# First not layer with the rows as stationary operand, and rows gathered in halves

**Trace summary.** The page is one execution under the profiler, slowest core; times in us unless marked ns, Lnnn a source line. Parts: engine busy times, 40 slices in busy tenths (PEclk is TensorE's granted clock), DMA queues, the critical chain, the costliest instruction groups (busy, mean ns, idle before and its releaser), DMA issues.

```text
span 171.7 us, 2702 instructions; the slowest of 8 cores (168.6 to 171.7 us)
## 1 busy us (share of the span) xinstructions
PE 164.9 (96%) x1043; PEld 149.5 (87%) x1043; DVE 118.1 (69%) x155; ACT 99.2 (58%) x123; POOL 26.7 (16%) x21
## 2 busy tenths in 40 slices
PE   6987999999999999999999999999999999999983
PEld 5766999998888889999998888899999988888982
DVE  3372496775667875875464999985884379999721
ACT  2251686746836547445547978755433398777620
POOL 2500088300300403541513000000000000000000
PEclk9997899999999999999999999999999999999999
DMA  4899999999999997654778999999998764998000
GB/s 53 253 252 294 257 324 298 312 315 312 331 256 312 330 328 233 172 201 122 203 142 268 176 348 297 315 320 361 328 318 260 226 219 151 253 266 325 9 0 0
DMA packets 12867, 41.81 MB, mean 243 GB/s; under 512 B 2591, under 2 KB 2719, under 8 KB 12854
## 3 DMA queue, kind: packets, MB, share of 16 engines
q1 hardware_dynamic: 10550, 37.44, 69.5%
q0 software_dynamic: 2304, 4.20, 11.2%
HBM read 45.82 MB, written 0.00 MB: 267 GB/s over the span
## 4 chain that ended last, share of the span: by engine, by line
PE 90%; DMA 5%; issue 1%; DVE 1%; POOL 1%; ACT 0%; POOLq 0%; DVEq 0%
PE acc_ps L471 14%; PE acc_ps L473 14%; PE acc_ps L472 14%; PE acc_ps L391 13%; PE acc_ps L390 13%; PE acc_ps L389 13%; PE fill_ps L353 5%; DMA rows<-tables,lists 4%; DMA num_sb<-numbers 1%; PE acc_ps L359 1%; POOL rows L308 1%; PE acc_ps L386 1%; PE acc_ps L465 1%; PE acc_ps L387 0%; PE acc_ps L407 0%
## 5 line engine op out<-in xcount | busy, mean ns | idle before, releaser
L675 DVE TENSOR_TENSOR wsp<-wraw,wsp 128x1024 fp32r<-128x1024 f32 x69 | 82.8, 1223 | 28.7 <-ACT wsp L489 25.3
L489 ACT ACTIVATE wsp<-wraw 128x1024 fp32r<-128x1024 f32 x69 | 72.2, 1060 | 38.6 <-PE acc_ps L391 16.7
L389 PE MATMUL acc_ps<-X,wsp 128*128 128x256 f32 x188 | 54.1, 288 | 0.0
L391 PE MATMUL acc_ps<-X,wsp 128*128 128x256 f32 x188 | 53.3, 284 | 0.0
L390 PE MATMUL acc_ps<-X,wsp 128*128 128x256 f32 x188 | 53.3, 284 | 0.0
L471 PE MATMUL acc_ps<-wsp,X 128*128 128x512 f32 (+1 forms) x114 | 43.4, 380 | 0.0
L473 PE MATMUL acc_ps<-wsp,X 128*128 128x512 f32 (+1 forms) x114 | 42.6, 373 | 0.0
L472 PE MATMUL acc_ps<-wsp,X 128*128 128x512 f32 (+1 forms) x114 | 42.5, 373 | 0.0
L389 PEld LDWEIGHTS acc_ps<-X,wsp 128*128 128x128 f32 x188 | 36.3, 193 | 0.1
L390 PEld LDWEIGHTS acc_ps<-X,wsp 128*128 128x128 f32 x188 | 36.2, 192 | 0.1
L391 PEld LDWEIGHTS acc_ps<-X,wsp 128*128 128x128 f32 x188 | 36.1, 192 | 0.0
(11 more groups left out here) (76 smaller groups left out, 66.1 us busy)
## 6 DMA issues: line engine op xcount, KB each, us to landing
wraw<-units SPq DMA_DIRECT2D x69, 512.0 KB, 9.1
late<-late_bias SPq DMA_DIRECT2D x1, 640.0 KB, 17.2
pair<-dense SPq DMA_DIRECT2D x1, 324.0 KB
staged<-bias_rows SPq DMA_DIRECT2D x1, 141.1 KB
rows<-tables,lists POOLq DMA_INDIRECT x8, 11.6
rem<-tables,lists POOLq DMA_INDIRECT x8, 5.8
ident<-ident_in SPq DMA_DIRECT2D x1, 72.0 KB
num_sb<-numbers SPq DMA_DIRECT2D x1, 48.0 KB, 2.5
```

Of the source, the lines that this page charges most:

```text
L389: pe.matmul(out, w[:, 0, :], x[:, :, 0, :], start=first, stop=False)
L391: mm = pe.matmul(out, w[:, 1, :], x[:, :, 0, :], start=False, stop=last)
L489: act.activation(wsp[:, u % SPLIT, 0, :], wraw[:, u % RAW, :], ACT.Copy).then_inc(w_hi, 1)
L675: dve.tensor_tensor(wsp[:, u % SPLIT, 1, :], wraw[:, u % RAW, :], wsp[:, u % SPLIT, 0, :].bitcast(f32), ALU.subtract).then_inc(w_split, 1)
```

**Timings so far.**

| what | value |
|---|---|
| time, 3 runs | 172.86 us (172.78 to 173.01) |
| profiled execution | 173.53 us, span 171.7 us (core 3; cores 168.6 to 171.7) |
| granted TensorE clock of core 3, whole span | 0.990 of full |
| busy: PE, DVE, ACT, POOL | 164.9, 118.1, 99.2, 26.7 us |
| DMA | 41.81 MB, mean 243 GB/s |
| warm-ups (28) start; first transposition of a row | 1.59 us; 11.03 us |
| TensorE's waits for others, whole span | 1.6 us (memset), 1.4 us (row gather), 0.6 us (ScalarE's copy of a row block), 0.4 us (staged) |

**Computes.**

```python
e = stack([tbl_f[ids[:, f]] for f in range(8)], axis=1)        # 1024 x 8 x 1024, fp32
x_not = e[:, [2, 3], :]
t = tanh(relu(x_not @ Wn1 + bn1) @ Wn2 + bn2)                   # n1, n2: 1024 x 1024 weights
iv = e.at[:, [2, 3], :].set(t)
def pair_fuse(pairs, W1, b1, W2, b2):
    v = concatenate([iv[:, pairs[:, 0]], iv[:, pairs[:, 1]]], axis=-1)
    return relu(v @ W1 + b1) @ W2 + b2
z = (pair_fuse([[0, 1], [2, 3]], Wa1, ba1, Wa2, ba2).sum(1)
     + pair_fuse([[4, 5]], Wo1, bo1, Wo2, bo2).sum(1) + unpaired fields) / count
h = relu(concatenate([z, dense_ctx], 1) @ W_top1 + b_top1)
y = relu(h @ W_top2 + b_top2) @ W_top3
```

**Modification.** n1 leaves the turned form: the transposed rows are stationary, 512 weight columns move, VectorE adds the bias (a new load that writes it to all 128 partitions, 512 KB, in the queue behind unit 3), and its results are transposed by four fills with relu. The two not rows are gathered as four halves of 512 columns. Units 0 and 1 are first multiplied with row 0 alone, then with row 1; the first sum opens with its high products. Of the row transpositions four stand before the first product. 24 warm-ups stand before the transpositions and 2 behind them, in place of 28 before. Units 2 and 3 are split at other points of the two engines' order, and the small bias rows are loaded behind unit 5 instead of 3.

```diff
-EARLY = {(0, 3): 2, (1, 1): 3}
+EARLY = {(0, 0): 2, (0, 1): 3}
-TURNED = ("n1", "a1")
+TURNED = ("a1",)
-BIAS_AT = 1
+BIAS_AT = 2
-WARM_UPS = 28
+WARM_UPS, MORE_WARM_UPS = 24, 2
+ROWS_FIRST = [(0, (0,)), (1, (0,)), (0, (1,)), (1, (1,)), (2, (0, 1)), (3, (0, 1))]
 FILLS = (
-    [Fill(-1, -1, "row", 0, 0), Fill(-1, -1, "row", 0, FB), Fill(-1, -1, "row", 1, 0, blocks=2)]
-    + [Fill(0, 0, "row", 1, 2, blocks=2), Fill(0, 2, "row", 1, FB)]
+    [Fill(-1, -1, "row", 0, 0, blocks=2), Fill(-1, -1, "row", 0, 2, blocks=2)]
+    + [Fill(0, 0, "row", 1, 0), Fill(0, 1, "row", 0, FB), Fill(1, 1, "row", 1, FB)]
+    + [from_stage("relu", AT["n1", 1], 1, X_HID[0], 0, "n1", 0), from_stage("relu", AT["n1", 1] + 1, 0, X_HID[1], 0, "n1", 1)]
+    + [from_stage("relu", AT["n2", 0], 0, X_HID[0], 1, "n1", 0), from_stage("relu", AT["n2", 0], 1, X_HID[1], 1, "n1", 1)]
...
 def splits_after(unit):
-    n1_end = AT["n2", 0] - 1
-    first = {0: [], 1: list(range(4, SPLIT + 2)), n1_end - 1: [], n1_end: [n1_end + SPLIT - 1, n1_end + SPLIT]}
+    first = {0: [], 1: list(range(4, SPLIT + 2))}
...
         @block.sync
-            sp.wait_ge(row_in[0], 16)
+            sp.wait_ge(half_in[0][1], 16)
             for u in range(2, RAW):
                 load(u)
                 if u == 3:
+                    sp.dma_start(late[:, 0:H], first_bias.to_broadcast([P, H])).then_inc(first_bias_in, 16)
+                if u == 5:
                     sp.dma_start(bias_raw, bias_rows).then_inc(bias_in, 16)
...
         @block.gpsimd
-            for s in range(NOTS):
-                gather(rows[:, s, :], tables, L_NOT + s, row_in[s])
+            half_rows = tables.rearrange("r (h c) -> (r h) c", h=2)
+            for c in range(2):
+                pool.wait_ge(lists_ready, c + 1)
+                for s in range(NOTS):
+                    gather(rows[:, s, c * COLS:(c + 1) * COLS], half_rows, L_NOT + c * NOTS + s, half_in[c][s])
...
         @block.tensor
+            def open_sum(ps, unit):
+                slot = unit.slots[0]
+                pe.wait_ge(fill_hi, 1)
+                for d in range(unit.chunks):
+                    for part in range(2):
+                        pe.matmul(ps, X[:, slot, unit.k0 + d, 0, :], wsp[:, 0, part, d * COLS:(d + 1) * COLS],
+                                  start=d == 0 and part == 0, stop=False)
+                pe.wait_ge(fill_lo, 1)
+                for d in range(unit.chunks):
+                    pe.matmul(ps, X[:, slot, unit.k0 + d, 1, :], wsp[:, 0, 0, d * COLS:(d + 1) * COLS],
+                              start=False, stop=False)
...
             for n, f in fills_at(-1):
                 fill(n, f)
+            warm_up(fill_ps[3], MORE_WARM_UPS)
...
-                for j, unit in enumerate(stage_units):
-                    u = FIRST_UNIT[i] + j
+                order = ROWS_FIRST if i == 0 else [(j, range(len(x.slots))) for j, x in enumerate(stage_units)]
+                for j, sums in order:
+                    unit, u = stage_units[j], FIRST_UNIT[i] + j
...
-                    parts = 0
-                    for r, slot in zip(unit.results, unit.slots):
+                    parts = sums[0]
+                    for r, slot in [(unit.results[m], unit.slots[m]) for m in sums]:
+                        if (u, r) == (0, 0):
+                            open_sum(bank(i, r)[:, :], unit)
+                            begun[r] = True
+                            for n, f in fills_at(u, parts):
+                                fill(n, f)
+                            continue
...
         @block.vector
-                dve.tensor_copy(lists[:, L_NOT:L_PAIR], slot_row[:, 0:NOTS]).then_inc(lists_ready, 1)
+                for c in range(2):
+                    dve.tensor_scalar(lists[:, L_NOT + c * NOTS:L_NOT + (c + 1) * NOTS], slot_row[:, 0:NOTS],
+                                      2.0, float(c), ALU.mult, ALU.add).then_inc(lists_ready, 1)
...
+                elif name == "n1":
+                    dve.wait_ge(first_bias_in, 16)
+                    dve.wait_ge(bias_split, 1)
+                    add = late[:, half]
...
                 for i, r in WHOLE.get(u, ()):
-                    if STAGES[i][0] in ("o1", "z"):
+                    if STAGES[i][0] in ("n1", "o1", "z"):
                         read_result(u, i, r)
```

More of the change, by code:

```diff
@@ L22 @@
 SLOTS = NOTS + 2 * ANDS + 2 * ORS
-L_NOT, L_PAIR, L_REST, L_FROM = 0, NOTS, SLOTS, SLOTS + F
+L_NOT, L_PAIR, L_REST, L_FROM = 0, 2 * NOTS, NOTS + SLOTS, NOTS + SLOTS + F
 LISTS = L_FROM + SLOTS
@@ L161, in read_by_act @@
 def read_by_act(stage):
-    return STAGES[stage][0] in TURNED + ("n2", "t1")
+    return STAGES[stage][0] in ("n2", "a1", "t1")
 def read_count(stage, result):
@@ L171, in turned_for, with tower @@
 def turned_for(name, slot, k):
-    if name == "n2":
-        return k // 2 + 1
     if name == "z" and slot == X_AND:
-        return KC // 2 + k // FB + 1
+        return k // FB + 1
     return None
-def tower(nc, tables, units, bias_rows, late_bias, dense, numbers, ident_in, y_dram):
+def tower(nc, tables, units, bias_rows, first_bias, late_bias, dense, numbers, ident_in, y_dram):
     f32, f32r, i32 = mybir.dt.float32, mybir.dt.float32r, mybir.dt.int32
@@ L231, in tower @@
         bias_in, late_in, dense_in = sem("bias_in"), sem("late_in"), sem("dense_in")
+        first_bias_in = sem("first_bias_in")
         raw_in = [sem(f"raw_in{s}") for s in range(RAW)]
@@ L238, in tower @@
         cleared = sem("cleared")
-        row_in = [sem(f"row_in{s}") for s in range(SLOTS)]
+        half_in = [[sem(f"half_in{c}{s}") for s in range(NOTS)] for c in range(2)]
+        row_in = {s: sem(f"row_in{s}") for s in range(NOTS, SLOTS)}
         rem_in, rem_steps = sem("rem_in"), sem("rem_steps")
@@ L254, in wait_read, with turned_views @@
             engine.wait_ge(act_read if read_by_act(i) else dve_read, read_count(i, r))
[L256 to L263, removed]
+        def turned_views(i):
+            c = STAGES[i][1]
             kept = pair[:, :, :].rearrange("p r (t f x) -> p (r t) f x", t=2, f=ANDS)[:, :, 0, :]
@@ L294, in _ @@
                 if u == LATE_AT:
+                    sp.wait_ge(dve_read, 2 * NOTS)
                     sp.dma_start(late[:, :], late_bias.to_broadcast([P, LATE_COLS])).then_inc(late_in, 16)
@@ L313, in _ @@
             pool.memset(rem[:, :], 0.0).then_inc(cleared, 1)
-            pool.wait_ge(lists_ready, 1)
-            for s in range(NOTS):
-                gather(rows[:, s, :], tables, L_NOT + s, row_in[s])
-            pool.wait_ge(lists_ready, 2)
+            half_rows = tables.rearrange("r (h c) -> (r h) c", h=2)
[3 more added lines that the diff above has]
+                    gather(rows[:, s, c * COLS:(c + 1) * COLS], half_rows, L_NOT + c * NOTS + s, half_in[c][s])
+            pool.wait_ge(lists_ready, 3)
             pool.wait_ge(w_hi, PAIRS_FROM + 1)
@@ L322, in _ @@
                 gather(rows[:, s, :], tables, L_PAIR + s - NOTS, row_in[s])
-            pool.wait_ge(lists_ready, 3)
+            pool.wait_ge(lists_ready, 4)
             pool.wait_ge(w_hi, UNPAIRED_FROM + 1)
@@ L342, in fill @@
                 if f.kind == "row":
-                    pe.wait_ge(row_in[f.slot], 16)
+                    pe.wait_ge(half_in[f.k0 // FB][f.slot], 16)
                 elif f.kind == "field":
@@ L377, in turned_products @@
                             if t == 0 and n is not None:
-                                pe.wait_ge(fill_hi if u == 0 and d == 0 else fill_lo, n + 1)
+                                pe.wait_ge(fill_lo, n + 1)
                         out = bank(i, t // 2)[:, t % 2 * 2 * P:(t % 2 + 1) * 2 * P]
@@ L384, in turned_products @@
                         last = j == len(STAGES[i][2]) - 1 and d == unit.chunks - 1 and t % 2 == 1
[L385 to L388, removed]
                         pe.matmul(out, w[:, 0, :], x[:, :, 0, :], start=first, stop=False)
@@ L510, in read_turned @@
                 act.wait_ge(unit_done, u + 1)
[L511 to L518, removed]
+                if c:
+                    act.wait_ge(turned_lo, c)
+                kept = pair[:, r, :]
                 for t in range(2):
@@ L523, in read_turned @@
                 ins.then_inc(act_read, 1)
[L524 to L528, removed]
             def split_pairs(i):
                 act.wait_ge(and_ready, STAGES[i][1] + 1)
-                values, hi, _ = turned_views(i, 1)
+                values, hi, _ = turned_views(i)
                 act.activation(hi, values, ACT.Copy).then_inc(turned_hi, 1)
@@ L553, in _ @@
                 for i, r in WHOLE.get(u, ()):
-                    if STAGES[i][0] == "n1":
-                        read_turned(u, i, r)
                     if STAGES[i][0] == "n2":
@@ L651, in unpaired_rows @@
             def unpaired_rows():
-                dve.wait_ge(lists_ready, 2)
+                dve.wait_ge(lists_ready, 3)
                 add_up(tmp[:, :], is_fld[:, NOTS:SLOTS, :].rearrange("p s f -> p f s"), ALU.max)
```

(13 more changed lines are left out.)

**Effect.** Slower: a run takes 6.3% more time than it did.

The changed kernel takes 184.24 us (median of 10 runs, 183.45 to 186.03). Against the kernel before on the same chips the ratio is 1.0628, 95% interval 1.0579 to 1.0677: 6.3% slower, about 11 us, where 170.1 us was forecast.

A forecast was written before the change was run, and what follows sets the result against it. TensorE was taken to set the time. The second layer's first weights product 4.0 us earlier, less 0.9 for fills and 0.3 for short waits, gave 172.9 - 2.8 = 170.1 us, range 168.7 to 172.6.

The forecast's parts named there:

- The first product at 11.4 us, 3.1 us earlier: Start of TensorE's products: row 0's first half gather lands near 10 us, so the first product starts 3.1 us earlier.
- Full clock in place of 0.81 over 11 to 20 us: Early first-layer products: with no long gap behind the warm-ups, TensorE gets full clock where 0.81 was granted.
- 36.2 us for the second layer's first weights product: Sum of start, products, transpositions, fills and bias products up to the second layer: 36.2 instead of 40.21 us, 4.0 earlier.
- the forecast's own 0.9 and 0.3 us: Deductions from the 4.0 us gain: 0.9 for the last two relu fills, within the second layer, and 0.3 for short waits.
- 0.23 us per product of 512 columns, 0.44 us per fill (four transpositions): TensorE's pace: 96 products at 0.23 us, 22.1 us in all, and four new relu fills at 0.44 us each.
- 0.3 us for short waits, the first relu fill behind VectorE among them: TensorE's waits at late splits of units 2 and 3 and the second stage's first relu fill: 0.3 us taken off.
- Later stages shift as a block: Everything after the second layer keeps its length and moves earlier together: 172.9 - 2.8 = 170.1 us.
- The way to slower, with a chance of 0.11 and about 174 us: First layer: earlier pair-row gathers and the bias load delay units 4 to 7, starving TensorE 4 us or more; slower 0.11.
- Its other half: Within the way to slower: unit 2 is split earlier, so six pair-row gathers (3 MB) start earlier beside units 4 to 7.

**Why the prediction was wrong.**

**Main cause.** The change made TensorE depend, in the middle of the first layer, on a read that it had not needed there, and put 512 KB more ahead of the weights that this read stands behind. (The weights come in units of 512 KB, four to each half of a layer; the split of a unit is its preparation by ScalarE and VectorE before TensorE can use it. The changed kernel adds the first layer's bias from a new load of 512 KB.) The transposed rows became the stationary operand, so the first half's sums are read by VectorE and transposed by TensorE in its own order, behind the products of unit 4. VectorE's read stands behind the split of unit 7, and unit 7 was split at 32.0 us (median of the cores), 5.6 us later than the 26.3 before. TensorE stood for 4.4 to 9.1 us. On the slowest core the sums were whole at about 26.5 us and read at 37.7. The same happened more mildly at the start of the second layer, behind units 10 and 11 (0.4 to 1.7 us on four of the cores). With the splits put later in the order, the kernel took 179.45 us; without the bias load, 180.25 (one execution); with both, 175.0, which is 9.2 of the 11 to 12 us lost.

The sentences on the order stand on the trace; the Trainium skill ("TensorE: Matmul & The Clock Gate", section "Architectural detail: the array is 16x 32x32, not 1x 128x128") says the same of the engines: the queues of ScalarE and VectorE on trn2 are strictly first in, first out. The trace agrees: VectorE idled for 4.05 us in front of the split of unit 7 while the sums, whose read came next but for the small bias rows, were ready.

**Point by point.**

- *The first product at 11.4 us, 3.1 us earlier.* Right: 11.6 on the slowest core, 10.7 in the median, against 13.3 before, a gain of 2.7. The Trainium skill ("Perfetto Trace Analysis", section "DMA Optimizations") says that splitting DMAs into smaller chunks may let some of them start sooner; the transposition of the first row began at 10.63 us with half a row landed, and in so far the trace agrees. But the gain ended at unit 2. Its split starts at about 17 us before and after (16.9 and 17.2), and TensorE, through with units 0 and 1, waited there for the row block that VectorE splits behind it, 1.4 us on the slowest core. An early start is worth no more than the next thing to land allows.
- *Full clock in place of 0.81 over 11 to 20 us.* It came as forecast (granted clock 1.00 in the changed kernel). But 0.81 was the property of one core: in the kernel before the seven other cores were granted 1.00 in that stretch, and core 2's products began at 13.0 us. The forecast took the slowest core's hiccup for the kernel's. That also inflated the gain: 36.2 us for the second layer's first weights product was set against the slowest core's 40.21 us, a gain of 4.0, where the median core had it at about 37.6 us (37.1 for the bias products and 0.5 from them to it). By that core the same sum would have given 1.4 us there and, less the forecast's own 0.9 and 0.3 us behind it, about 0.2 us in all (an estimate). And the clock was lost again: over 28 to 36 us it was 0.71 (0.50 from 32 us on), and the products after the long wait ran 0.43 us apart. The Trainium skill ("Perfetto Trace Analysis", section "Matmul Optimizations") says that the engine scales its power with its utilization and asks for matmuls back to back. The changed kernel's trace agrees: clock 1.00 with TensorE busy for 8.06 of 9 us, 0.71 with 1.38 of 8.
- *0.23 us per product of 512 columns, 0.44 us per fill (four transpositions).* Right: 0.23 us, and 0.35 us per fill at full clock (41.83 to 42.18 us).
- *0.3 us for short waits, the first relu fill behind VectorE among them.* This is the step that failed. It was taken for a queueing delay of a fraction of an instruction, as if VectorE had work and not a wait ahead of the read. On the slowest core it measured 9.1 us at the first of these fills, 0.8 at the second layer's start and 1.4 at unit 2: 11.3 us for 0.3. The forecast had the diff that moves the splits and the loads, but did not ask when the unit would land whose split stands just ahead of the read.
- *Later stages shift as a block.* Right, 120.6 and 120.7 us from the second half of the second layer to the end. It made the loss pass through to the end undiminished.
- *The way to slower, with a chance of 0.11 and about 174 us.* It named the new load and the gathers of the pair rows that share the DMA engines with units 4 to 7. The bias load alone, put into the kernel before, cost 3.4 us (ratio 1.0199; 5.0 us by the median of all four executions). Its other half did not come: unit 2 was not split earlier (17.2 us for 16.9), and the first gather of the pair rows was issued at 19.1 us for 18.8. Those gathers do hold the weights up, as the kernel with them held back until unit 7 was split took 180.2 and 181.3 us, but they ran beside the same units before the change. What this way missed is that TensorE would stand behind VectorE's read and not only behind the units themselves.

**Why 0.5 MB cost more than its bytes.** At the whole rate, about 300 GB/s, they are 1.7 us. The weights had only part of it. DMA queues of the changed kernel's slowest core, 28 to 36 us: packets, MB, share of the engines.

```profile
q1 hardware_dynamic: 432, 1.57, 66.4%
q0 software_dynamic: 428, 0.61, 35.0%
```

The gathers are q0, the weights q1. At 1.57 MB in 8 us the load would hold the weights up by 0.524 / 0.196 = 2.7 us, an estimate from this one stretch. Measured were 3.3 us at unit 7 in the kernel before with the load added, and 4.4 us between the changed kernel with and without it. The rest is not explained. Reading the same data from 128 separate rows moved unit 7 by only 1.0 us, so it is not mainly the one row that all partitions read. Nor does the load explain all of unit 7's 5.6 us: 1.3 us remain without it, and 2.4 between the changed kernel and the one before with the load added.

**What stays.** With the splits later and the load out, 175.0 us is still 1.5% above the kernel before by the ratio (interval 0.9% to 2.2%), about 2.6 us. The marks place it: the first product is 2.7 us earlier, the first layer takes 26.5 us for 23.7, the first half of the second 13.4 us for 11.4. Four fills of 0.35 us are 1.4 of that. The waits for unit 2 and the row block behind it (0.6 to 2.1 us on five cores), for the last half of a gathered row (1.8 us on one core, 3.3 on the slowest, where it landed at 21.0 us) and for the second read (0.5 to 1.0 us on five cores) are the rest by the trace. So the gathering in halves, which gave the early start, took time back on two cores. No run took these apart. Nor was the plain remedy tried, to put the first relu fills later in TensorE's order, at the end of the first layer.

**What to carry to other kernels.**

When a layout change adds a step on the saturated engine that consumes another engine's result, follow that result back through the other engine's order to the transfer it stands behind, and compare landing times, not instruction times. A new load ahead of a stream is to be priced at no less than the share of the rate that the stream has at that moment (2.7 us here by that share, 1.7 by the whole rate, 3.3 to 4.4 measured), and from a typical core's trace as well as the slowest one's: a clock or a gap that only one core shows is not a gain to be had.

**What the runs showed of the hardware.**

With the gathers' queue active, a 512 KB load delayed the weights queued behind it by 3.3 to 4.4 us; the core's total rate over 28 to 36 us was 273 GB/s in the changed kernel and 315 in the one before. And a stall of TensorE costs more than its length: after 9.1 us of waiting, at a granted clock of 0.50, five products ran about 0.43 us apart and no longer 0.23, about 1 us on top.
